# Layer normalisations with the reciprocal roots laid out as diagonals, and two successive normalisations in one pass

**Trace summary.** One profiled execution on the slowest core, in us unless ns is written; L12 is line 12 of the kernel. 1 busy time (PEld: TensorE's weight loads), 2 busy tenths in 40 slices (PEclk: granted clock), 3 DMA queues, 4 the chain that ended last, 5 costly groups with the idle time before them and its releaser, 6 DMA issues. The chain is left out here.

```text
span 3189.8 us, 36551 instructions
## 1 busy us (share of the span) xinstructions
PE 2548.3 (80%) x12972; PEld 1685.4 (53%) x12972; DVE 1306.2 (41%) x2177; ACT 848.7 (27%) x1571; POOL 579.0 (18%) x577
## 2 busy tenths in 40 slices
PE   5999798478765554679978948999988888589996
PEld 3444345255544432479866625555556444456664
DVE  4777303456643443476433223233323433512222
ACT  1555312223212221143224312222223111112221
POOL 3110001433321001233103531000011000022222
PEclk7999798689876776689979966678787888689998
DMA  3000000100002110200020230000000000431113
GB/s 70 1 1 1 27 0 14 12 1 1 1 1 80 33 25 12 88 1 1 1 104 26 82 93 10 1 1 1 1 10 22 1 0 0 168 114 33 33 30 98
DMA packets 46352, 95.65 MB, mean 30 GB/s; under 512 B 18147, under 2 KB 29403, under 8 KB 44294
## 3 DMA queue, kind: packets, MB, share of 16 engines
q1 hardware_dynamic: 27656, 58.30, 5.6%
q0 software_dynamic: 15296, 26.36, 3.2%
q10 hardware_dynamic: 3256, 9.00, 1.0%
HBM read 70.83 MB, written 22.80 MB: 29 GB/s over the span
## 5 line engine op out<-in xcount | busy, mean ns | idle before, releaser
L593 PE MATMUL m_ps<-m_w,m_xt 128*128 (+1 forms) x744 | 293.1, 535 | 0.4 <-issue 0.4
L942 DVE TENSOR_TENSOR m_hid<-m_act_g,m_ps 128x229 f32<-128x229 f32 (+1 forms) x168 | 64.6, 385 | 381.2 <-ACT m_act_g L762 381.2
L627 PE MATMUL m_ps<-m_w,m_ht 114*128 (+2 forms) x744 | 182.6, 386 | 9.6 <-ACT m_y L783 9.3
L593 PEld LDWEIGHTS m_ps<-m_w,m_xt 128*128 128x128 f32 (+1 forms) x744 | 134.1, 191 | 101.0 <-issue 85.3
L2945 DVE TENSOR_REDUCE ta_mx<-ta_ps_s 128x2 f32<-128x1024 f32 x128 | 150.6, 1219 | 49.8 <-PE ta_ps_s L2788 49.8
L1678 PE MATMUL sb_ps<-sb_uh,s_abc 128*128 128x276 f32 x768 | 152.5, 295 | 5.7 <-POOL sb_ul L1784 5.5
L627 PEld LDWEIGHTS m_ps<-m_w,m_ht 114*128 114x128 f32 (+2 forms) x744 | 133.9, 191 | 30.7 <-issue 15.3
L2903 ACT ACTIVATE ta_pt<-ta_ps_s 128x1024 f32<-128x1024 f32 x128 | 124.7, 1023 | 67.6 <-PE ta_ps_s L2804 66.8
L699 POOL DMA_INDIRECT s_y<-m_y,m_slot x84 | 83.3, 992 | 323.5 <-ACT m_y L783 303.6
L1678 PEld LDWEIGHTS sb_ps<-sb_uh,s_abc 128*128 128x128 f32 x768 | 124.3, 191 | 7.3 <-POOL sb_ul L1784 3.6
L2508 DVE TENSOR_REDUCE q2s_mx<-q2s_ps_s 128x2 f32<-128x330 f32 (+1 forms) x64 | 56.5, 883 | 155.8 <-PE q2s_ps_s L2231 120.7
(11 more groups left out here) (762 smaller groups left out, 5343.6 us busy)
## 6 DMA issues: line engine op xcount, KB each, us to landing
m_w<-in_m_w SPq DMA_DIRECT2D x8, 2144.0 KB
m_w<-in_m_w SPq DMA_DIRECT2D x1, 5120.0 KB
f0e_w<-in_f_w SPq DMA_DIRECT2D x27, 128.0 KB, 2.1
f0e_gate<-s_gate SPq DMA_DIRECT2D x9, 256.0 KB, 3.6
tx_w<-in_L_txt_w SPq DMA_DIRECT2D x2, 1024.0 KB, 6.0
s_extra<-f0r_zero SPq DMA_DIRECT2D x1, 2016.0 KB
s_rows<-f0r_rows SPq DMA_DIRECT2D x2, 1008.0 KB
f0x_rows<-s_extra SPq DMA_DIRECT2D x1, 2016.0 KB
```

The source lines that it names most:

```text
L593: mm = nc.tensor.matmul(ps[0:n, u_bank(q, c), 0:2 * (f1 - f0)], xt[q % 2][:, k, 0:n], both[:, :, k, f0:f1], start=(k == 0), stop=(k == KD ...
L627: mm = nc.tensor.matmul(ps[0:n, Y_BANK, 0:D], ht[q % 2][0:FT[f], f, 0:n], of[0:FT[f], f * D:(f + 1) * D], start=(f == 0), stop=(f == NF - 1))
L942: v.tensor_tensor(hid[q % 2][:, f0:f1], act_g[q % len(act_g)][:, f0:f1], ps[:, u_bank(q, c), f1 - f0:2 * (f1 - f0)], ALU.mult).then_inc(hi ...
```

**Timings so far.**

- time, median of 3 runs (all: 3210.01, 3177.2, 3207.1): 3207.1 us
- profiled execution, its own time: 3191.58 us
- span of the profiled execution: 3189.8 us
- TensorE matmul busy: 2548.3 us (80%)
- VectorE busy: 1306.2 us (41%)
- ScalarE busy: 848.7 us (27%)
- GpSimd busy: 579.0 us (18%)
- mean granted TensorE clock: 0.827

**Task.**

```python
def _layernorm(x, axis=-1, eps=1e-05):
    m = jnp.mean(x, axis=axis, keepdims=True)
    v = jnp.var(x, axis=axis, keepdims=True)
    return (x - m) / jnp.sqrt(v + eps)
...
h = h + _L1_attn_ref(_layernorm(h, axis=-1), ...)   # begins with its own _layernorm(x, gamma, beta)
...
h = h + _L3_attn_ref(_layernorm(h, axis=-1), ...)   # begins with exact_rmsnorm(x, g), eps 1e-06
```

**Change tried.** The order of work in a normalisation becomes one loop over chunks on each engine: ScalarE squares chunk i, takes the root for chunk i - 2 and writes the diagonal of chunk i - 3; VectorE centres chunk i, inverts i - 3 and scales i - 4. ScalarE writes each token tile's reciprocal root as a diagonal matrix (identity scaled per partition), and TensorE spreads a chunk of 366 or 512 tokens with one product of the 1/256 matrix and that diagonal (the root's scale takes up the factor). A first square root is issued ahead of the loop. Gamma and beta move from VectorE to GpSimd. The two pairs of successive normalisations become one pass each: the second is applied to the same centred chunk with its own root of the same variance, `sqrt(v (1 + e) + c)`, a second set of diagonals and a second product, and two fused VectorE operations with gamma; where there is a beta, GpSimd adds it. The splitting of the scan's four weights follows that one pass, its subtractions shared by GpSimd and VectorE. Loops with register counters become unrolled ones. Lines removed in long runs are left out (they are in the listing above).

```diff
@@ -115,22 +115,19 @@
 
 class LayerNorm:
 
-
-
-
-
-
-    def __init__(self, sc, tag, src, out, avg, ident, eps, ps, gamma=None, beta=None, rms=False,
-                 chunks=CH, width=CN, final=None):
+    def __init__(self, sc, tag, src, out, g, ps, gamma=None, beta=None, chunks=CH, width=CN, final=None,
+                 second=None, add_to=None):
         self.n, self.w = chunks, width
         self.tile = RN if width == CN else P
         self.tiles = width // self.tile
-
         self.final = final or (lambda k, i: self.at(self.out, k, i))
-        self.src, self.out, self.avg, self.ident, self.ps = src, out, avg, ident, ps
-        self.eps, self.gamma, self.beta, self.rms = eps, gamma, beta, rms
+        self.src, self.out, self.avg, self.ident, self.ps, self.eps = src, out, g.avg, g.ident, ps, g.eps
+        self.gamma, self.beta, self.second, self.add_to = gamma, beta, second, add_to
+        self.sets = 1 if second is None else 2
         self.sq = sc.sb(tag + "_sq", [P, KD, chunks * width])
-        self.rstd = sc.sb(tag + "_rstd", [P, chunks, self.tiles])
+        self.rstd = sc.sb(tag + "_rstd", [P, chunks, self.sets, self.tiles])
+        self.diag = sc.sb(tag + "_diag", [P, 2, self.sets, width])
+        self.warm = sc.sb(tag + "_warm", [P, 1])
         self.mean_ready = sc.sem(tag + "_mean_ready")
         self.centred = sc.sem(tag + "_centred")
         self.squared = sc.sem(tag + "_squared")
@@ -138,101 +135,136 @@
         self.var_ready = sc.sem(tag + "_var_ready")
         self.std_ready = sc.sem(tag + "_std_ready")
         self.rstd_ready = sc.sem(tag + "_rstd_ready")
+        self.laid_out = sc.sem(tag + "_laid_out")
+        self.spread_2 = sc.sem(tag + "_spread_2")
+        self.scaled_2 = sc.sem(tag + "_scaled_2")
         self.spread = sc.sem(tag + "_spread")
         self.scaled = sc.sem(tag + "_scaled")
         self.normed = sc.sem(tag + "_normed")
 
     def at(self, t, k, i):
...
+        return t[:, k, i * self.w:(i + 1) * self.w]
 
     def all(self, t, i):
-        return t[:, :, bass.ds(i * self.w, self.w)]
+        return t[:, :, i * self.w:(i + 1) * self.w]
 
     def tensor(self, nc, pe):
...
+        mm_ = nc.tensor.matmul
+        r = self.tile
+        for i in range(self.n):
+            for k in range(KD):
+                mm = mm_(bank(self.ps, i, P, self.w), self.avg[:], self.at(self.src, k, i), start=(k == 0),
+                         stop=(k == KD - 1))
+            mm.then_inc(self.mean_ready, 1)
 
         def variance(i):
             pe.wait_ge(self.sq_summed, i + 1)
             if i >= 2:
                 pe.wait_ge(self.std_ready, i - 1)
             for t in range(self.tiles):
-                at = i * self.w + t * self.tile
-                mm = nc.tensor.matmul(self.ps[0:self.tile, 6 + i % 2, t:t + 1], self.sq[:, 0, at:at + self.tile],
-                                      self.avg[:, 0:1], start=True, stop=True)
+                at = i * self.w + t * r
+                mm = mm_(self.ps[0:r, 6 + i % 2, t:t + 1], self.sq[:, 0, at:at + r], self.avg[:, 0:1], start=True,
+                         stop=True)
             mm.then_inc(self.var_ready, 1)
 
...
+        def spread(i, n):
+            return mm_(self.ps[:, i, 0:self.w], self.avg[0:r, :], self.diag[0:r, i % 2, n, :], start=True, stop=True)
+
+        for i in range(self.n + 2):
+            if i < self.n:
+                variance(i)
+            if 0 <= i - 1 < self.n:
+                pe.wait_ge(self.laid_out, i)
+                if self.second is not None:
+                    spread(i - 1, 1).then_inc(self.spread_2, 1)
+                else:
+                    spread(i - 1, 0).then_inc(self.spread, 1)
+            if self.second is not None and i >= 2:
+                pe.wait_ge(self.scaled_2, i - 1)
+                spread(i - 2, 0).then_inc(self.spread, 1)
+
+    def gpsimd(self, nc, pool, landed=()):
+        for i in range(self.n + 5):
+            if i < self.n:
+                pool.wait_ge(self.squared, i + 1)
+                nc.gpsimd.tensor_tensor(self.at(self.sq, 0, i), self.at(self.sq, 0, i), self.at(self.sq, 1, i),
+                                        ALU.add).then_inc(self.sq_summed, 1)
+            n = i - 5
+            if n >= 0 and self.gamma is not None:
+                for sem, value in landed if n == 0 else ():
+                    pool.wait_ge(sem, value)
+                pool.wait_ge(self.scaled, n + 1)
+                for k in range(KD):
+                    last = nc.gpsimd.tensor_scalar(self.final(k, n), self.at(self.out, k, n), self.gamma[:, k:k + 1],
+                                                   self.beta[:, k:k + 1], ALU.mult, ALU.add)
+                last.then_inc(self.normed, 1)
+            if n >= 0 and self.second is not None and self.second[3] is not None:
+                pool.wait_ge(self.scaled_2, n + 1)
+                for k in range(KD):
+                    to = self.at(self.second[0], k, n)
+                    nc.gpsimd.tensor_scalar(to, to, self.second[3][:, k:k + 1], None, ALU.add)
 
     def scalar(self, nc, act):
-
-        for i in range(self.n):
-            if not self.rms:
+        ac = nc.scalar
+        r = self.tile
+        ac.activation(self.warm[:], self.eps[:, 0:1], ACT.Sqrt)
+        for i in range(self.n + 3):
+            if i < self.n:
                 act.wait_ge(self.centred, i + 1)
...
+                ac.activation(self.all(self.sq, i), self.all(self.out, i), ACT.Square).then_inc(self.squared, 1)
+            n = i - 2
+            if 0 <= n < self.n:
+                act.wait_ge(self.var_ready, n + 1)
+                v = self.ps[0:r, 6 + n % 2, 0:self.tiles]
+                if self.second is not None:
+                    e, col = self.second[1], 2 if self.second[1] == 1.0e-5 else 3
+                    ac.activation(self.rstd[0:r, n, 1, :], v, ACT.Sqrt, scale=(1.0 + e) / 65536,
+                                  bias=self.eps[0:r, col:col + 1])
+                last = ac.activation(self.rstd[0:r, n, 0, :], v, ACT.Sqrt, scale=1.0 / 65536, bias=self.eps[0:r, 1:2])
+                last.then_inc(self.std_ready, 1)
+            n = i - 3
+            if n >= 0:
+                act.wait_ge(self.rstd_ready, n + 1)
+                if n >= 2:
+                    act.wait_ge(self.spread, n - 1)
+                for s in range(self.sets):
+                    for t in range(self.tiles):
+                        last = ac.activation(self.diag[0:r, n % 2, s, t * r:(t + 1) * r], self.ident[0:r, 0:r],
+                                             ACT.Identity, scale=self.rstd[0:r, n, s, t:t + 1])
+                last.then_inc(self.laid_out, 1)
+
+    def vector(self, nc, dve, landed=()):
+        ve = nc.vector
+        r = self.tile
+        for i in range(self.n + 5):
+            if i < self.n:
                 dve.wait_ge(self.mean_ready, i + 1)
...
+                ve.tensor_tensor(self.all(self.out, i), self.all(self.src, i), bank2(self.ps, i, KD, self.w),
+                                 ALU.subtract).then_inc(self.centred, 1)
+            n = i - 3
+            if 0 <= n < self.n:
+                dve.wait_ge(self.std_ready, n + 1)
+                of = self.rstd[0:r, n].rearrange("p s t -> p (s t)")
+                ve.reciprocal(of, of).then_inc(self.rstd_ready, 1)
+            n = i - 4
+            if self.second is not None and 0 <= n < self.n:
+                for sem, value in landed if n == 0 else ():
+                    dve.wait_ge(sem, value)
+                to, _, gamma, _ = self.second
+                dve.wait_ge(self.spread_2, n + 1)
                 for k in range(KD):
...
+                    last = ve.scalar_tensor_tensor(self.at(to, k, n), self.at(self.out, k, n), gamma[:, k:k + 1],
+                                                   self.ps[:, n, 0:self.w], ALU.mult, ALU.mult)
+                last.then_inc(self.scaled_2, 1)
+            n = i - 5 if self.second is not None else i - 4
+            if 0 <= n < self.n:
+                dve.wait_ge(self.spread, n + 1)
+                ve.tensor_tensor(self.all(self.out, n), self.all(self.out, n), bank2(self.ps, n, KD, self.w),
+                                 ALU.mult).then_inc(self.scaled if self.gamma is not None else self.normed, 1)
+        if self.add_to is not None:
+            for n in range(self.n):
+                dve.wait_ge(self.normed, n + 1)
+                ve.tensor_tensor(self.all(self.add_to, n), self.all(self.add_to, n), self.all(self.out, n), ALU.add)
 
 
 class Shared:
@@ -265,8 +296,8 @@
         @block.vector
         def _(dve):
             nc.vector.memset(g.avg[:], 1.0 / D)
-            nc.vector.memset(g.eps5[:], 1.0e-5)
-            nc.vector.memset(g.eps6[:], 1.0e-6)
+            for n, eps in enumerate((1.0e-5, 1.0e-5 / 65536, 1.0e-10 / 65536, 1.0e-11 / 65536)):
+                nc.vector.memset(g.eps[:, n:n + 1], eps)
 
 
 def first_of_max(nc, chain, scores, top, ranked, hot, rank, top_rank, full=(RN, RT, NE)):
```

(72 more changed lines are left out.)

**Predicted.** Normalisations stand between barriers, so their changes go straight into the time; inside, TensorE sets the pace. Gains of 15 + 20 + 12 + 5 = 52 us give 3155 us, 1.6% less, between 3120 and 3188.

**Outcome.** Run time went up by 0.66%.

The changed kernel takes 3221.03 us (median of 12 runs, 3206.09 to 3230.24) against 3199.89 us before (12 runs, 3177.2 to 3210.01): ratio 1.0066, 95% interval 1.0045 to 1.0087. It is slower by two thirds of a per cent.

A forecast was written before the change was run, and what follows sets the result against it.

The forecast's parts named there:

- The clock: TensorE in stretches of waits: a lower granted clock may take back some of the gain; no size given.
- The merging: Scan's pair and last attention's, one pass each: 64.60 to 44 us, gain 20; 48.30 to 33, gain 15.
- near 3.2 us a chunk: Merged pass: VectorE centres, inverts and multiplies about twice per chunk, 0.92 us each; some 19 us for six chunks.
- The other passes: Six of the other seven normalisation passes: 2 us off each, 12 in all.
- One product for three: Spreading on TensorE in the other seven passes: one product replaces three; counted within their little gain, no separate size.
- the three diagonals a chunk: ScalarE in the other seven passes: three added diagonals a chunk, about 0.26 us each, limiting the gain.
- the tie of centring to reciprocals: VectorE's order in the other seven passes: centring now tied to reciprocals, limiting the gain; no separate size.
- The delta net's last pass, with gamma and beta,: Pass of 32.00 us: VectorE's 21.68 us lose gamma and beta, gain 5 us.
- The strongest way to the other side: ScalarE reloading tables, two 1.28 us loads in each of 50 chunks: 128 us, near 3280; slower by over 1%: 0.03.

**Why the prediction was wrong.**

It forecast 3155 us (3120 to 3188) and a gain of 52 us; the kernel took 3221.03 us, 0.66% more than before.

**The main cause.** The diagonals put ScalarE between the reciprocal and the spreading, inside a ring of queues that each engine works off in order: on ScalarE the diagonals of chunk i - 1 stand behind the root of chunk i, which needs that chunk's variance; on TensorE the variance of chunk i + 1 stands behind the spreading of chunk i - 1, which needs those diagonals. So root (0.26 us), diagonals (0.96), spreading (1.59) and variance (1.24) run one after another, hardly overlapping, 3.83 us a chunk, where the kernel before passed a chunk in 2.52 us at the same low clock; in the merged passes a round took 6.06 us. With every instruction kept, the time fell to 3170.32 us when ScalarE wrote the diagonals ahead of the next root, and to 3169.15 us when TensorE made the variance one step earlier instead. With the diagonals still written by ScalarE but TensorE spreading the reciprocal root itself, it fell to 3120.75; without them at all to 3113.60. Of the 107 us between the changed kernel and the one without diagonals, the order accounts for about 51, waiting for the diagonals even in the better order for about 50, each with what it did to the clock, and writing them for about 7 (a difference that the spread of the runs doesn't resolve). That TensorE then makes three products instead of one is no part of this: they take nearly the same time, 1.62 and 1.59 us. The traces place it in the same stages: added up from first mean to last result, the scan's with its weights, the normalisations took 293 us before, 320 in the changed kernel, 269 and 270 with the ring cut, and 202 without diagonals.

The Trainium skill, "PSUM — Partial Sum Buffer", section "Engine vs sequencer instructions", calls the queues of ScalarE, VectorE and GpSimd strict FIFO and says that matmuls keep program order. The trace agrees: diagonals whose reciprocal was done by 556.64 us began at 560.16, behind a root that waited for TensorE.

**The clock made it worse.** With TensorE waiting 1.21 us before each spreading, and 2.22 in the merged pass, its granted clock was 0.66 in the delta net's first normalisation and 0.59 in the last attention's; in the middle of the latter it stood at 0.50, the lower of its two levels (1.2 and 2.4 GHz). There a spreading takes 1.59 us instead of 0.88 and a variance 1.24 instead of 0.70. An estimate from these rows: at the higher level the ring of 3.83 us would have been 1.25 us shorter, so about a third of it is the clock; the 2.58 us left would still be about twice the 1.33 us of a round without diagonals. Without diagonals the clock was 0.88 and 0.99 in the two stretches. The Trainium skill, "TensorE: Matmul & The Clock Gate", section "What's actually happening", says that the throttled state is the default and activity releases it; the two stretches agree, but no run here held the clock while keeping the ring, so its share stays an estimate. Waiting is not all there is to it either: with the diagonals ahead of the root, TensorE was busy 8.11 of 9.20 us in one stretch and stayed at 0.50. There a round took 2.47 us, and 1.71 a little before at 1.00, so much of the 50 us left in the better order may be the clock too; what kept it low there is not shown.

Point by point:

- *The merging* was priced at 15 us in the last attention (48.3 to 33) and 20 in the scan. It brought 0.7 (47.2 to 46.5) and 3.6 (63.1 to 59.5), each from the first mean to the next stage. The step that failed is the pace of "near 3.2 us a chunk", read from VectorE's busy time. VectorE did not set it: the ring took 6.06 us. The prediction had itself named TensorE as the engine that sets the pace, and TensorE's own work in that pass, 2.81 + 1.24 = 4.05 us a chunk at the lower clock, was already longer. The merging was not overrated as such: without diagonals the last attention's pass took 22.8 us and the scan's with its weights 42.3, where 33 and 44 were forecast.
- *The other passes* were to gain 2 us each. The four plain ones of six chunks lost 3 to 8 us each (the delta net's first, 24.2 to 31.1), the text block's two went from 30.0 to 28.1 and from 25.5 to 28.9. Without diagonals these passes and the one with gamma and beta at the delta net's end gained about 46 us together, where the prediction had 17, and the whole kernel took 87 us less than before: the new order of work, without the diagonals, was worth more than forecast. Which part of it (the single loop, the early first root, gamma and beta on GpSimd) brought what was not separated. The prediction saw the three diagonals a chunk and the tie of centring to reciprocals, but added up work instead of following the waits of one chunk around all engines.
- *One product for three* gained next to nothing, as the columns stay the same: 1.59 against 1.62 us at the lower clock, 0.88 against 0.91 at the higher.
- *The delta net's last pass, with gamma and beta,* was to gain 5 us and lost 4.3 (30.9 to 35.2). Without diagonals it took 25.4 us from its first mean to its last addition, so the diagonals with their ring, and not gamma and beta on GpSimd, made the loss.
- *The clock* was named as something that "may take some back", without a price. It belonged in the sum: the change alters when TensorE waits, and both its operations nearly double at the lower level. The spreading of 1.62 us that the prediction read was one at the lower level; one round earlier in the same pass it took 0.91.
- *The strongest way to the other side* was named wrongly: ScalarE went through squares, roots and diagonals without a table load; five loads of 1.28 us stand ahead of the loops, at the first root, where the change put them. The ring was not among the rivals at all.

My own second theory fell too: an earlier reciprocal on VectorE, meant to cut a ring that I supposed there, cost 37 us beside the diagonals ahead of the root alone (3206.89 against 3170.32), because the centring then stood behind a wait for the root. What held the merged passes once the diagonals came first (4.79 us a chunk) was the two buffers of the diagonals, as the trace has it: ScalarE was idle 2.66 us until a spreading had freed one. No run gave them a third buffer.

**What to carry to other kernels.**

Before moving a small step to an idle engine, follow one item through all queues, with their order: if its wait ends behind another item's wait on the same engine, and that one needs work queued behind this item elsewhere, the pipeline is a ring, whatever the busy times say. In a loop written in slots, put on each engine first what is ready longest (the oldest item), and check that no slot of a later item waits ahead of it. Price TensorE's steps at both clock levels when the change alters how long it waits: here a variance and a spreading took 0.70 and 0.88 us at the higher, 1.24 and 1.59 at the lower.

**What the runs showed of the hardware.**

A product of 122 x 366 in float32 took 0.88 us at the higher granted clock and 1.59 at the lower, as three products of 122 x 122 did with 0.91 and 1.62: cutting the moving operand in three cost 0.03 us. Three activations that write 122 x 122 diagonals took 0.96 us together, six 1.82. GpSimd's pair of multiply-adds on 512 columns took 1.52 us in the text block's first normalisation of the changed kernel, where VectorE's took 1.00 in the kernel before.
